# An eight-core audio tower: x loaded once, some turns by DMA, some keys in plain float, small steps by column, new orders

## The chip, the cores and the metric

The kernel runs on all 8 cores of one Trainium2 chip. The metric is the device time in microseconds of the slowest core, as the median of several runs. Each core handles 16 of the 128 sequences; the cores exchange nothing.

## The reference, cut to what matters

Every sequence is 250 x 256 floats. Two neighbouring time steps are fused, which gives T = 125 rows of C = 256 channels, and then a gelu with a skip branch, causal attention and a quantised gated inner layer follow:

```python
xp = x.reshape(B, T, 2, C)
fused = layernorm(einsum('btkc,ock->bto', xp, conv_w) + conv_b, ln1_g, ln1_b)
h = layernorm(gelu(fused + mean(xp, axis=2)), ln2_g, ln2_b)
n = layernorm(h)
scores = where(causal, n @ qk @ n.T / 16, -inf)
h = h + softmax(scores) @ n @ ov
n = layernorm(h)                       # the inner layer, F = 1024
gate = silu(act_quant(n) @ ternary(w_gate).T)
up = act_quant(n) @ ternary(w_up).T
h = h + act_quant(gate * up) @ ternary(w_down).T
```

act_quant rounds a row to 127 steps of its largest absolute value; ternary rounds a weight to -1, 0 or 1 times the mean absolute weight.

## The kernel before, in words

The 16 sequences of a core are 8 pairs. A step such as `conv:3` works on a pair and one such as `silu:5` on one sequence. Each of the four computing engines runs its steps in one row that is written out by hand in a table (`TENSOR_ORDER`, `VECTOR_ORDER`, `SCALAR_ORDER`, `GPSIMD_ORDER`, L31 to L116). Before a step, the engine waits for the semaphores of the steps whose results it reads or overwrites; nothing is reordered at run time. The queue of SyncE (SP) issues all loads in the order of `LOADS` (L123), and then the stores.

x is loaded twice. `xT` is the turned form (channels on partitions) for the products of `conv` (L931), and `x_rows` the plain form for the skip branch: GpSimd's `skip_sum` (L384) adds the two time steps of `x_sb`, `skip_shift` (L390 on GpSimd, L650 on DVE) adds the doubled ln1_b, and DVE's `add_skip` (L732) joins this with the scaled conv result. A layer norm is `stats`, `moments` (L665, L669), `var_eps`, `rstd` (a power on GpSimd, L372) and `shift` or a DVE `norm`.

For attention, `turn_h` (L942) transposes the normed rows of a pair on PE, `copy_hT` brings them to SBUF, `hT_hi` and `hT_lo` split them into two reduced-precision parts, and `make_aT` (n qk) and `make_v` (n ov) run three passes over those parts (L951). `make_scores` gives the scores in PSUM; DVE's `mask_scores` (L785) adds the causal mask, writes them to SBUF and keeps each row's maximum, `neg_max` (L792) scales it, `exp`, `turn_p`, `make_pv` and `add_att` (L802, or `att_scale` and a GpSimd add) finish.

The inner layer quantises a pair (`q_max`, `q_top`, `q_inv`, `q_scale`, `q_round`), transposes it on PE (`turn_q`, L1007) and copies it (`copy_qT`). Then come, for each sequence, `make_gate` and `make_up` (L1016), `silu` (L580), `times_up` (L838), `u_max` (L843), `u_top`, `u_inv`, `u_scale`, `u_round` (L446), `turn_u` (eight PE transposes, L1037), `copy_uT` (L587), `down` (L1046) and `add_ffn`. The rounding leaves a whole number in the lower 16 bits of a float, and the PE turn moves those bits as bf16:

```python
def rounded(values):
    return values.bitcast(BF16).rearrange("p (c two) -> p c two", two=2)[:, :, 0]
```

The PSUM results other than gate and up share a ring of four banks, taken in turn.

## Time and profile before

| | |
|---|---|
| median of 3 runs | 169.91 us (169.83 to 176.68) |
| the profiled execution's own time | 169.15 us |
| its span, slowest core | 167.4 us |
| spans of all cores | 165.3 to 167.4 us |
| mean granted TensorE clock of that core | 0.939 |
| packets of DMA | 15.28 MB |

The span runs from the first to the last instruction of the slowest core; the time of the execution holds 1.75 us more. Busy time counts an engine's instructions, waits not. A row of the line view gives the busy time of a group, the mean duration of one instruction, and the idle time that the engine had just before the group. An idle engine costs nothing where another is the bound.

### The profile page before, as it was taken

The page shows a single profiled execution, that of the slowest core. Times are in us where ns is not written, and L with a number is a line of the kernel's source. Part 1 is how long each engine was busy: PE and PEld are TensorE (multiplying, and loading weights), DVE is VectorE, ACT ScalarE, POOL GpSimd, SP SyncE. Part 2 cuts the span into 40 slices and gives each one's busy share as a digit, 9 for nine tenths or more (in the row PEclk, how much of TensorE's full clock was granted, in tenths as well). Part 3 has the DMA queues.
Part 4 walks back from the last instruction along what each step waited for, and adds up shares of the span by engine and source line. Part 5 has one row for each costly group of instructions (what it writes and reads, how often), then busy time and mean ns, then how long its engine had stood idle before and what let it go on. Part 6 is the DMA issues. An engine that isn't in the chain of part 4 may idle for free.

```text
span 167.4 us, 3140 instructions; the slowest of 8 cores (165.3 to 167.4 us)
## 1 busy us (share of the span) xinstructions
PE 140.3 (84%) x910; PEld 115.8 (69%) x910; DVE 134.5 (80%) x368; ACT 111.8 (67%) x220; POOL 124.0 (74%) x215
## 2 busy tenths in 40 slices
...
GB/s 98 191 206 273 217 231 265 224 244 404 310 250 185 28 2 0 6 0 0 0 0 4 0 0 2 6 0 0 4 24 39 0 61 6 28 33 65 61 35 150
DMA packets 5370, 15.28 MB, mean 91 GB/s; under 512 B 797, under 2 KB 1431, under 8 KB 4970
## 3 DMA queue, kind: packets, MB, share of 16 engines
...
q14 instruction: 9, 0.07, 0.1%
...
## 4 chain that ended last, share of the span: by engine, by line
PE 45%; DMA 15%; POOL 10%; DVE 9%; SPq 8%; issue 8%; ACT 3%; DVEq 0%; ACTq 0%; POOLq 0%
DMA x_sb<-in_x_rows 15%; PE ring L951 10%; PE ring L1046 7%; PE up_ps L1016 6%; PE gate_ps L1016 6%; PE ring L981 5%; PE ring L1037 4%; POOL rstd L372 3%; SPq L323 3%; PE ring L931 3%; SPq L315 2%; POOL attn_lo L406 2%; PE ring L998 2%; DVE u_max L843 1%; DVE stats L665 1%
## 5 line engine op out<-in xcount | busy, mean ns | idle before, releaser
L931 PE MATMUL ring<-conv_sb,xT 128*125 128x256 f32 x128 | 37.0, 443 | 9.8 <-DMA xT<-in_x_turned 6.8
L931 PEld LDWEIGHTS ring<-conv_sb,xT 128*125 128x125 f32 x128 | 26.9, 220 | 15.8 <-DMA xT<-in_x_turned 7.7
L384 POOL TENSOR_TENSOR x_sb<-x_sb 125x512 f32<-125x512 f32 x8 | 10.9, 1357 | 22.2 <-DMA x_sb<-in_x_rows 22.2
L372 POOL TENSOR_TENSOR rstd<-var_eps,neg_half 125x2 f32<-125x2 f32 x24 | 18.9, 790 | 1.1 <-DVE var_eps L685 0.4
L838 DVE TENSOR_TENSOR u<-u,up_ps 125x1024 f32<-125x1024 f32 x16 | 19.3, 1207 | 0.0
L843 DVE TENSOR_REDUCE u_max<-u 125x1 f32<-125x1024 f32 x16 | 19.2, 1202 | 0.1
L580 ACT ACTIVATE u<-gate_ps,step_gate 125x1024 f32<-125x1024 f32 x16 | 17.8, 1115 | 1.6 <-PE gate_ps L1016 1.6
L446 POOL TENSOR_SCALAR u<-u,u_scale 125x1024 f32<-125x1024 f32 x15 | 16.9, 1128 | 0.4
L1016 PE MATMUL up_ps<-w_tern,qT 128*125 128x512 bf16 x64 | 16.5, 380 | 0.4 <-issue 0.4
L1046 PE MATMUL ring<-w_tern,uT 128*125 128x256 bf16 x128 | 16.6, 273 | 0.1
L1016 PE MATMUL gate_ps<-w_tern,qT 128*125 128x512 bf16 x64 | 16.5, 380 | 0.0
L1046 PEld LDWEIGHTS ring<-w_tern,uT 128*125 128x125 bf16 x128 | 14.2, 137 | 1.6 <-issue 0.6
L481 ACT ACTIVATE rows<-rows 125x512 f32<-125x512 f32 x3 | 1.9, 630 | 19.1 <-DVE rows L732 19.1
L440 POOL TENSOR_SCALAR n<-n,q_scale 125x256 f32<-125x256 f32 x16 | 9.6, 607 | 4.5 <-DVE q_scale L823 4.2
L951 PE MATMUL ring<-hT_hi,attn_lo 128*128 128x250 f32 x32 | 7.7, 325 | 5.6 <-issue 2.1
L981 PE MATMUL ring<-hT,aT 128*125 128x125 f32 x64 | 9.5, 296 | 2.7 <-ACT aT L537 2.7
L587 ACT ACTIVATE uT<-ring 128x1000 bf16<-128x1000 int16 x11 | 10.9, 1009 | 0.8 <-PE ring L1037 0.3
L981 PEld LDWEIGHTS ring<-hT,aT 128*125 128x125 f32 x64 | 8.5, 206 | 3.5 <-ACT aT L537 3.1
L1016 PEld LDWEIGHTS up_ps<-w_tern,qT 128*125 128x125 bf16 x64 | 8.0, 137 | 3.9 <-issue 0.6
L732 DVE SCALAR_TENSOR_TENSOR rows<-rows,rstd,x_sb 125x256 f32<-125x256 f32 x16 | 9.9, 632 | 0.9 <-POOL rstd L372 0.6
L1037 PEld LDWEIGHTS ring<-ident_b,u 125*128 125x128 bf16 x128 | 8.1, 98 | 3.7 <-issue 1.7
L414 POOL TENSOR_TENSOR hT_lo<-hT,hT_hi 128x500 fp32r<-128x500 f32 x7 | 9.2, 1316 | 1.8 <-ACT hT_hi L531 1.0
...
## 6 DMA issues: line engine op xcount, KB each, us to landing
...
xT<-in_x_turned SPq DMA_DIRECT2D x7, 500.0 KB, 18.5
...
conv_sb<-in_conv_w SPq DMA_DIRECT2D x2, 256.0 KB, 5.6
vec<-in_vectors SPq DMA_DIRECT2D x2, 256.0 KB, 11.9
```

The costliest lines, as they stand in the source:

```text
L372: pool.tensor_tensor(rstd[k][0:T, pair(p)], var_eps[k][0:T, pair(p)], neg_half[0:T, :], ALU.pow).then_inc(signal(f"rstd_{k}", p), 1)
L384: pool.tensor_tensor(x_sb[0:T, pair(p), 0:C], x_sb[0:T, pair(p), 0:C], x_sb[0:T, pair(p), C:2 * C], ALU.add).then_inc(signal("skip_sum", p ...
L446: pool.tensor_scalar(values, values, u_scale[0:T, i:i + 1], ROUNDER, ALU.mult, ALU.add).then_inc(signal("u_round", i), 1)
L580: act.activation(u[0:T, i % UBUFS, :], gate_ps[0:T, :], ACT.Silu, scale=step_gate[0:T, i:i + 1]).then_inc(signal("silu", i), 1)
L838: dve.tensor_tensor(u[0:T, i % UBUFS, :], u[0:T, i % UBUFS, :], up_ps[0:T, :], ALU.mult).then_inc(signal("times_up", i), 1)
L843: dve.tensor_reduce(u_max[0:T, i:i + 1], u[0:T, i % UBUFS, :], AX_X, ALU.max, apply_absolute_value=True).then_inc(signal("u_max", i), 1)
L931: pe.matmul(dst, xT[:, PAIR * p + n, j, :], conv_sb[:, j, :], start=(j == 0), stop=False)
L951: last = pe.matmul(dst, lhsT_of(lhsT, d), rhs_of(rhs, d), start=(k == 0 and d == 0), stop=(k == len(passes) - 1 and d == CC - 1))
L981: last = pe.matmul(dst[0:T, n * T:(n + 1) * T], aT[:, p % 2, e, n * T:(n + 1) * T], hT[:, p % 2, e, n * T:(n + 1) * T], start=(e == 0), st ...
L1016: last = pe.matmul(dst[0:T, hh * FH:(hh + 1) * FH], qT[:, (i // PAIR) % 2, c * PAIR + i % PAIR, 0:T], wT[:, c, hh * FH:(hh + 1) * FH], sta ...
L1037: last = pe.transpose(bf16_bank(dst, FC)[:, j, 0:T], rounded(u[0:T, i % UBUFS, j * P:(j + 1) * P]), ident_b[0:T, 0:T])
L1046: last = pe.matmul(dst[0:T, 0:C], uT[:, i % 2, j, 0:T], wdT[:, j, :], start=(j == 0), stop=(j == FC - 1))
```

## The change

**x once.** The load of x_rows goes. `sum_x` adds the two time steps and the doubled ln1_b in the turned form (`zx`; on DVE two instructions for 5 pairs, on GpSimd three for 3 pairs), PE's new step `turn_x` transposes it, and `add_skip` reads the result in PSUM. ln1_b is now a column vector, and the conv bias is spread over 64 partitions instead of 128.

```diff
-            def skip_sum(p):
-                pool.wait_ge(loaded[f"x{p}"], X_LOADED)
-                pool.tensor_tensor(x_sb[0:T, pair(p), 0:C], x_sb[0:T, pair(p), 0:C], x_sb[0:T, pair(p), C:2 * C],
-                                   ALU.add).then_inc(signal("skip_sum", p), 1)
...
+            def sum_x(p):
...
+                for c in range(CC):
+                    last = dve.scalar_tensor_tensor(out=zx[:, p % ZX_BUFS, :, c, :], in0=xT[:, pair(p), c, :],
+                                                    scalar=b1_cols[:, c:c + 1], in1=xT[:, pair(p), CC + c, :],
+                                                    op0=ALU.add, op1=ALU.add)
...
+            def turn_x(p):
...
+                        last = pe.transpose(dst[0:T, n * C + c * P:n * C + (c + 1) * P],
+                                            zx[:, p % ZX_BUFS, n, c, :], ident[:, :])
```

**Turns by DMA.** q of the pairs 2 to 5 and u of the sequences 0, 2, 5, 7, 8 and 9 are no longer turned on PE. `q_int` and `u_int` take the rounding constant off and write bf16, and SP issues a DMA transpose:

```diff
+            def u_int(i):
+                act.wait_ge(*done("u_round", i))
+                act.wait_ge(*u16_free(i))
+                act.activation(u16[0:T, u16_slot(i), :], u[0:T, i % U_BUFS, :], ACT.Copy,
+                               bias=-ROUNDER).then_inc(signal("u_int", i), 1)
...
+            def turn_u(i):
+                sp.wait_ge(*done("u_int", i))
+                if i >= UT_BUFS:
+                    sp.wait_ge(*done("down", i - UT_BUFS))
+                sp.dma_start_transpose(uT[:, i % UT_BUFS, :, :], u16[:, u16_slot(i), :]).then_inc(u_turned(i)[0], 16)
```

**Keys in plain float.** For the pairs 3, 4 and 5 `hT_hi` and `hT_lo` do not exist; `make_aT` and `make_v` are four products each of the unsplit hT with qk or ov.

**Scores.** The mask is added by PE, as a product of the identity with a bf16 mask ahead of the scores. `copy_aT` carries the factor 1/16, `neg_max` is one negated row maximum of a pair straight from PSUM, and `exp` reads PSUM:

```diff
-                dve.tensor_tensor_reduce(probs[0:T, i % (2 * PAIR), :],
...
+                pe.matmul(dst[0:T, 0:PAIR * T], ident_b[0:T, 0:T], mask_b[0:T, :], start=True, stop=False)
...
+                dve.tensor_reduce(neg_max[0:T, pair(p)],
+                                  bank_of["make_scores", p][0:T, 0:PAIR * T].rearrange("p (n t) -> p n t", n=PAIR),
+                                  AX_X, ALU.max, negate=True).then_inc(signal("neg_max", p), 1)
```

**Small steps.** On DVE, steps over the two columns of a pair are written as two instructions of one column with a per-row scalar, and the floor of `q_top` is a 257th column that `q_max` reads along:

```diff
-                dve.tensor_scalar(q_scale[0:T, pair(p)], q_inv[0:T, pair(p)], QUANT_TOP, None,
-                                  ALU.mult).then_inc(signal("q_scale", p), 1)
...
+                for i in seqs(p):
+                    last = dve.tensor_scalar(q_scale[0:T, i:i + 1], q_inv[0:T, i:i + 1], QUANT_TOP, None, ALU.mult)
```

**Buffers and orders.** u has 6 buffers instead of 4, uT, hT and ffn 3 instead of 2; each step names its PSUM bank (`conv:2/0`); WARMUPS is 11 instead of 6. All four tables are new, and SP has one for turns and stores. A step may stand on another engine than before: DVE gets 6 more stats_2, 2 scale_2, 1 h_finish, 4 add_att, 2 copy_v, 1 copy_pT, 1 u_round, and loses 4 norm_a, 2 norm_3, 1 h_scale, 2 h_shift, 2 hT_hi, 1 hT_lo, 3 skip_shift, 3 copy_uT. One line of SP's table:

```diff
+SYNC_ORDER = """
+    turn_q:2 turn_q:3 turn_u:0 turn_q:4 turn_q:5 turn_u:2 turn_u:5 turn_u:7 turn_u:8 turn_u:9 store:1 store:2
```

SP, the first loads, before (in_x_rows is the plain x, in_x_turned the turned one, vec the broadcast vectors):

```order
L299 DMA conv_sb<-in_conv_w 128x512
L318 DMA xT<-in_x_turned 128x500
L299 DMA conv_sb<-in_conv_w 128x512
L318 DMA xT<-in_x_turned 128x500
L302 DMA vec<-in_vectors 128x256
L315 DMA xT<-in_x_turned 128x1000
L323 DMA x_sb<-in_x_rows 112x1024
L323 DMA x_sb<-in_x_rows 13x1024
L302 DMA vec<-in_vectors 128x512
L315 DMA xT<-in_x_turned 128x1000
L323 DMA x_sb<-in_x_rows 112x1024
L323 DMA x_sb<-in_x_rows 13x1024
```

and after:

```order
L367 DMA conv_sb<-in_conv_w 128x512
L369 DMA bias_c<-in_bias 64x256
L393 DMA xT<-in_x_turned 128x500
L367 DMA conv_sb<-in_conv_w 128x512
L372 DMA b_cols<-in_b 128x2
L393 DMA xT<-in_x_turned 128x500
L374 DMA vec<-in_lns 128x256
L389 DMA xT<-in_x_turned 128x1000 x2
L377 DMA vec<-in_lns 128x512
L380 DMA qk_sb<-in_qk 128x512
L382 DMA ov_sb<-in_ov 128x512
L389 DMA xT<-in_x_turned 128x1000 x2
```

The loads of x_sb are gone, and qk and ov moved ahead of the fourth pair's x.

PE, from the scores of a pair to the second product of the inner layer, before (L981 scores, L1007 turn_q, L998 make_pv, L1016 gate and up, L951 the three passes, L942 turn_h):

```order
L981 MATMUL ring<-hT,aT 125x125 x4
L1007 MATMUL ring<-ident_b,n 128x125 x4
L998 MATMUL ring<-v_sb,pT 125x256 x2
L1016 MATMUL gate_ps<-w_tern,qT 125x512 x4
L951 MATMUL ring<-hT_hi,attn_lo 128x250 x2
L951 MATMUL ring<-hT_lo,attn_hi 128x250 x2
L951 MATMUL ring<-hT_hi,attn_hi 128x250 x2
L951 MATMUL ring<-hT_hi,attn_lo 128x250 x2
L951 MATMUL ring<-hT_lo,attn_hi 128x250 x2
L951 MATMUL ring<-hT_hi,attn_hi 128x250 x2
L942 MATMUL ring<-ident,hn 128x125 x4
```

and after (L1264 scores with L1261 the mask, L1293 turn_q, L1311 gate and up, L1202 turn_h, L1282 make_pv, L1221 make_aT in plain float, L1274 turn_p):

```order
L1293 MATMUL ring<-ident_b,n 128x125 x4
L1261 MATMUL ring<-mask_b,ident_b 125x250
L1264 MATMUL ring<-hT,aT 125x125 x4
L1311 MATMUL up_ps<-w_tern,qT 125x512 x4
L1202 MATMUL ring<-ident,hn 128x125 x4
L1311 MATMUL gate_ps<-w_tern,qT 125x512 x4
L1282 MATMUL ring<-v_sb,pT 125x256 x2
L1221 MATMUL ring<-hT,qk_sb 128x250 x4
L1274 MATMUL ring<-ident,probs 125x125 x2
L1293 MATMUL ring<-ident_b,n 128x125 x4
L1311 MATMUL gate_ps<-w_tern,qT 125x512 x4
```

Up stands ahead of gate for the first sequence, and the product of qk is a single group of four.

ScalarE, its first steps, before (L481 and L487 are gelu, L524 the copies of ov and qk, L493 the squares):

```order
L481 ACT_TABLE_LOAD
L481 ACTIVATE rows<-rows 125x512
L524 CAST attn_hi<-ov_sb 128x512
L524 CAST attn_hi<-qk_sb 128x512
L487 ACTIVATE rows,y_sum<-rows 125x256 x2
L493 ACTIVATE x_sb,sq_sum<-rows,neg_mean 125x256 x2
L481 ACTIVATE rows<-rows 125x512
L498 ACTIVATE hn<-rows,shifta,rstda 125x256 x2
```

and after (L607 the copies of qk and ov, L617 and L622 gelu, L611 the absolute weights):

```order
L607 ACT_TABLE_LOAD
L607 CAST attn_hi<-qk_sb 128x512
L617 ACT_TABLE_LOAD
L617 ACTIVATE rows<-rows 125x512
L607 CAST attn_hi<-ov_sb 128x512
L617 ACTIVATE rows<-rows 125x512
L611 ACTIVATE u,w_abs<-w_raw 128x2048 x2
L622 ACTIVATE rows,y_sum<-rows 125x256 x2
```

The copy of qk now stands ahead of the first gelu, and the weights' absolute sums moved up by several steps.

## Rows read from the trace of the kernel before

**Rows 1.** The head of the page and its part 1: busy us, share, instructions.

```profile
span 167.4 us, 3140 instructions; the slowest of 8 cores (165.3 to 167.4 us)
...
PE 140.3 (84%) x910; PEld 115.8 (69%) x910; DVE 134.5 (80%) x368; ACT 111.8 (67%) x220; POOL 124.0 (74%) x215
```

**Rows 2.** Windows of core 2: us, busy PE, PEld, DVE, ACT, POOL, PEclk, DMA share, GB/s.

```profile
0.00:10.00 10.00, 5.61 (x19) 4.76 (x20) 0.08 (x1) 1.28 (x1) 1.75 (x14) 0.87 0.70 142
10.00:20.00 10.00, 8.88 (x41) 6.99 (x40) 4.40 (x12) 0.00 (x0) 3.38 (x4) 0.96 1.02 244
20.00:40.00 20.00, 14.16 (x57) 11.28 (x56) 15.25 (x50) 8.00 (x22) 11.38 (x14) 0.87 1.02 261
40.00:56.00 16.00, 11.15 (x45) 9.13 (x45) 13.16 (x41) 11.88 (x20) 15.14 (x21) 0.74 0.86 249
56.00:94.40 38.40, 33.43 (x228) 30.13 (x226) 33.84 (x101) 30.28 (x79) 35.61 (x46) 0.96 0.01 2
94.40:163.00 68.60, 66.06 (x521) 52.78 (x522) 66.78 (x166) 60.40 (x101) 56.60 (x118) 1.00 0.07 22
163.00:167.40 4.40, 0.98 (x8) 0.74 (x8) 0.97 (x2) 0.00 (x0) 0.13 (x1) 1.00 0.50 152
```

**Rows 3.** The chain that ended last, in order of time: start us, us, what.

```profile
15.43 24.61 DMA x_sb<-in_x_rows
```

**Rows 4.** Who waited for whom: us in total, times, longest us.

```profile
POOL x_sb L384 <- DMA x_sb<-in_x_rows: 22.2, 6, 12.9
...
ACT rows L481 <- DVE rows L732: 19.1, 3, 18.4
```

**Rows 5.** Groups of DVE by form: busy us, mean ns, idle before.

```profile
L732 DVE SCALAR_TENSOR_TENSOR rows<-rows,rstd,x_sb 125x256 f32<-125x256 f32 x16 | 9.9, 632 | 0.9 <-POOL rstd L372 0.6 <-issue 0.3
...
L785 DVE CUSTOM_DVE_ANT_0 probs<-ring,mask 125x125 f32<-125x125 f32 x16 | 4.2, 276 | 0.7 <-PE ring L981 0.7
...
L802 DVE SCALAR_TENSOR_TENSOR rows<-ring,p_inv,rows 125x256 f32<-125x256 f32 x6 | 2.7, 474 | 0.0
...
L792 DVE TENSOR_SCALAR neg_max<-s_max 125x2 f32<-125x2 f32 x8 | 2.6, 327 | 0.0
...
L785 DVE DVE_READ_ACCUMULATOR2_ANT s_max<- 125x1 f32 x16 | 1.3, 79 | 0.0
```

**Rows 6.** Small steps of DVE, by source line: ns min/median/max, first and last start us.

```profile
L823 DVE TENSOR_SCALAR q_scale<-q_inv x8: 144/164/853, 82.1 to 147.6; 125x2 f32<-125x2 f32 x8
...
L854 DVE RECIPROCAL u_inv<-u_top x16: 122/157/165, 98.8 to 160.0; 125x1 f32<-125x1 f32 x16
```

**Rows 7.** Groups of GpSimd by form, columns as in rows 5.

```profile
L372 POOL TENSOR_TENSOR rstd<-var_eps,neg_half 125x2 f32<-125x2 f32 x24 | 18.9, 790 | 1.1 <-DVE var_eps L685 0.4
...
L384 POOL TENSOR_TENSOR x_sb<-x_sb 125x512 f32<-125x512 f32 x8 | 10.9, 1357 | 22.2 <-DMA x_sb<-in_x_rows 22.2
```

**Rows 8.** A group of ScalarE by form.

```profile
L587 ACT ACTIVATE uT<-ring 128x1000 bf16<-128x1000 int16 x11 | 10.9, 1009 | 0.8 <-PE ring L1037 0.3 <-PE ring L1046 0.2 <-issue 0.2
```

**Rows 9.** Pieces of the chain on PE: start us, us, what.

```profile
55.66 1.73 PE ring L931 x8
...
101.27 0.43 PE ring L942 x4
...
101.70 1.41 PE ring L951 x12
...
103.11 0.46 PE ring L1037 x8
```

**Rows 10.** DMA issues: count, KB each, median us to landing.

```profile
xT<-in_x_turned SPq DMA_DIRECT2D x7, 500.0 KB, 18.5
...
conv_sb<-in_conv_w SPq DMA_DIRECT2D x2, 256.0 KB, 5.6
```

**Rows 11.** The issues of the stores, by tile: ns min/median/max, first and last start.

```profile
L334 SPq DMA_DIRECT2D out_rows<-rows x18: 316/375/1092, 124.3 to 165.2; - x18
```

**Rows 12.** The product with up, by source line: ns min/median/max, first and last start.

```profile
L838 DVE TENSOR_TENSOR u<-u,up_ps x16: 1186/1208/1222, 94.4 to 157.3; 125x1024 f32<-125x1024 f32 x16
```

More of the change, by code:

```diff
@@ new lines @@
+    q_steps:0 add_skip:14 add_skip:15 shift_3:1 q_scale:0 add_att:4 moments_2:6 add_att:5 neg_max:3 stats_3:5
+    stats_a:9 stats_a:8 moments_a:4 stats_3:4 moments_3:2 stats_2:14 var_eps_3:2 q_max:1 shift_a:4 stats_2:15
+    copy_v:5 copy_qT:0 q_inv:1 scale_2:13 neg_max:5 scale_2:12 inv_sum:3 h_finish:6 moments_2:7 stats_a:12 q_max:2
+    inv_sum:5 stats_a:13 add_att:7 moments_a:6 add_att:6 stats_3:6 stats_3:7 times_up:0 moments_3:3 q_inv:2
+    shift_a:6 u_max:0 add_att:10 times_up:1 add_att:11 stats_a:14 stats_a:15 neg_max:4 moments_a:7 hT_hi:6
@@ L78 @@
+    down_step:12 copy_uT:15 down_step:15 copy_uT:14 add_ffn:13 add_ffn:15 add_ffn:14
 """
 SCALAR_ORDER = """
[L80 to L83 removed]
```

1089 lines of the change are left out of this document (666 added, 423 removed).

## The prediction

> **What bounds the kernel now.** I read the page's head first: of a span of 167.4 us VectorE (DVE) is busy 134.5, PE 140.3, GpSimd 124.0, ScalarE 111.8 [rows 1]. No engine is full, so the question is where the idle time lies. The table of windows answers it [rows 2]. Up to 56 us the DMA engines are full and move some 250 GB/s, while DVE works 32.9 of 56 us (its first four windows, 0.08 + 4.40 + 15.25 + 13.16). From 94.4 us, where the first product of the inner layer is formed on DVE, to 163 us, DVE is busy 66.78 of 68.6 us and PE 66.06: both are wall to wall. Between, from 56 to 94.4, DVE has 4.6 us idle. So the first third is bound by loads and the pipeline's filling, the rest by DVE and PE together. The chain of waits says the same: one piece of 24.61 us is the transfer of x_sb [rows 3], and by the table of waits GpSimd sat 22.2 us before the sums of x and ScalarE 19.1 us before its first activations [rows 4].
>
> DVE's idle time adds up as 15.5 us before 20 us, 4.75 + 2.84 up to 56, 4.56 up to 94.4, 1.8 up to 163, and 3.4 in the tail, 32.9 together.
>
> **The change, part by part.**
>
> **Loads.** x_rows goes: 8 pairs x 125 rows x 1024 values x 4 bytes = 4.1 MB, and the broadcast vectors shrink by some 0.2 MB. What was moved up to 56 us is 13.06 MB (the sum of the first four windows, length times GB/s), so about 8.75 MB is left. Cumulated from the windows, the core had moved 1.42 MB at 10 us, 3.86 at 20 and 9.08 at 40 [rows 2]. Added in the new order of issues, first_xT1 is complete at 1.10 MB, xT4 at 4.07 MB and the last x at 8.75 MB, which by the same curve is about 9, 21 and 39 us; 13.0 MB took until 54 us. The loads end 15 us sooner. The gain is less than that, because DVE already worked through part of that time. What I take back: of the start, 3 us (the skip branch of pair 0 needs only first_xT and two small vectors, not x0; but ScalarE's first step is now the copy of qk, which lands at 2.78 MB, near 15.5 us, so that the first gelu, now behind a wait of 18.4 us and a table load [rows 4], moves from some 20 only to about 17.5); and of the 7.6 us idle between 20 and 56, 5.6, as five pairs are there by 21 us and each is over 5 us of DVE work. I keep 2.
>
> **DVE's load.** I work in means per instruction; where short steps follow each other they overlap, so that a sum of means is above the busy time it stands for. Gone: 16 mask steps at 276 + 79 ns, 5.7 us; the 8 steps neg_max<-s_max at 327, 2.6; 8 q_top of the same form, taken a little lower, 2.4 [rows 5]. add_skip read two SBUF tensors at 632 ns and now reads one of them from PSUM, as add_att does at 474 (PSUM, per-row scalar, rows): 16 x 158 = 2.5. Come: 8 row maxima over 250 PSUM elements, of which I take 0.36 each, between the mask step's 276 (125 elements) and add_att's 474 (256), 2.9 (bounds 2.2 and 3.8); 5 sum_x of two instructions like the 632 ns one, 6.3. The order tables move 18 large steps off DVE (norm_a 4, norm_3 2, h_scale 1, h_shift 2, hT_hi 2, hT_lo 1, skip_shift 3, copy_uT 3), about 0.65 each, 11.7, and 15 onto it (stats_2 6, scale_2 2, one h_finish, add_att 4, copy_v 2) with a u_round and a copy_pT, at about 0.5, 9.0. Small steps: some 2-column steps go elsewhere and the rest go by column, 5.0 less; three more pairs of moments_2, 1 more. Sum -5.7 - 2.6 - 2.4 - 2.5 - 11.7 - 5.0 + 2.9 + 6.3 + 9.0 + 1.0 = -10.7 of means, of which I count **-9 us** of busy time for the overlap, so 125.5 busy. The small steps are the least certain: the 2-column q_scale took 144 ns at best and 853 at worst, while the 1-column u_inv stayed within 122 to 165 [rows 6]. Split in columns each costs two short ones. Bounds for the small steps: +1 (two instead of one, nothing else) and -8.
>
> [...]
>
> **GpSimd** loses skip_sum, 8 x 1357 ns, and 5 skip_shift of nearly that size, some 17 us, two hT_lo, four add_att; it gains 3 sum_x of about 2.6 us, 6 q_scale, 14 small shift instructions of about 0.2, one q_int, one h_shift [rows 7]. Net about 12 us less, 112 of busy: no bound, and less in DVE's way. **ScalarE** trades 11 - 8 = 3 copy_uT of 1009 ns [rows 8] and 4 copy_qT for 6 u_int of the same size and 3 q_int; 4 att_scale and 6 squares with sums leave: about 4 us less. It hides beside DVE.
>
> **PE.** Pieces of the chain show undisturbed costs: conv 1.73 us for one sequence's 4 plain-float products (8 records), turn_h 0.43, one three-pass make 1.41 (12 products), turn_u 0.46 at most [rows 9]. turn_x adds 8 x 0.43 = 3.5 us. For pairs 3, 4 and 5 the three reduced-precision passes (1.41) become one plain-float pass of 4 products; conv's 4 products of the same width show 1.73, so 6 x 0.32 = +1.9. The mask product, as wide as one of those 12, adds 8 x 0.12 = 0.9. A q turn is half a u turn. Turns by DMA save 6 x 0.44 + 4 x 0.22 = 3.5. Net +2.8 on about 122 us of pure work: nothing in the first third, where PE waits; later it competes with DVE's gain, so I charge 1 us and keep 0 and 2.8 as ends.
>
> **Turns by DMA.** Ten DMA transposes on SP replace PE turn plus copy. No row shows one. The nearest: a 256 KB load lands 5.6 us after its issue in empty queues, a 500 KB one 18.5 in full ones [rows 10]; the last store ended 2.2 us after its issue (165.2 in a span of 167.4, [rows 11]). At that time of the kernel the queues are nearly empty (share 0.01 to 0.07, [rows 2]), so I take 4 us, between 2 and 5.6. In PE's order about five microseconds of other matmuls stand between turn_q:2's input and make_gate:4, and over ten between u_int:0 and down:0; behind u_int:9 hardly four. Cover is there for most; I charge 1 us, bounds 0 and 8 (ten times what exceeds the cover, at 5.6 us and one late queue). SP runs them in one row, so a late u_int holds the next q turn; behind it stand the stores, which wait for nothing else.
>
> **Sum.** Up to the first times_up, at 94.4 us before [rows 12], DVE has, counting the order by the same means, 54% of its work, 68.3 us of 125.5 (it was half, 66.7). Idle: 12.5 at the start, 2 in the loads, 4.5 after. 68.3 + 12.5 + 2 + 4.5 = 87.3 (was 94.4). Behind it: 57.2 + 1.8 + 3.4 = 62.4 (was 73.0), + 1 PE + 1 DMA turns = 64.4. Span 151.7 against 167.4. The profiled execution took 169.15, 1.75 more than its span, and the median of the runs is 169.91, 0.76 more: 151.7 + 2.5 = **154**.
>
> **Rivals.**
>
> *The load end is hidden anyway.* DVE is busy 0.86 of the windows 40 to 94 already, so the earlier x only lengthens queues of ready work and PE's order holds make_gate:0 behind as much attention work as before (60 us of pure PE work against 51). Then only DVE's 9 us less count: 169.9 - 9 = 161. Against it: 12.9 us of GpSimd's wait is one block at the start.
>
> *Everything packs.* DVE from 12.5 us on without a gap, tail 3.4: 12.5 + 125.5 + 3.4 + 2.5 = 144; with half of the inner gaps 147. For it: 66.78 of 68.6 in the last window shows that such orders can be kept. Against: the filling of a pipeline of four layer norms has chains of DVE and GpSimd steps (rstd 0.79 us each, [rows 7]).
>
> *The DMA turns are slow, and the kernel slower.* One mechanism: each transpose takes L on SP's queue, and down, make_gate, then silu and times_up wait in fixed order. About 5 us is covered; gain is 16 us, so with all ten late it decides from L = 5 + 16/10, about 6.6 us; at 8 us, less than half of the loaded landing, it gives 154 + 10 x 3 - 8 (the part of the turns with ten us of cover) = 176. For it: 18.5 us landing in full queues. Against: queues are empty then.
>
> [...]
>
> *It does not do what it says:* orders made for other durations than the chip's, so that each engine waits in turn. With DVE at the 0.86 of its windows 40 to 94 behind the first times_up too, where I took 57.2 of 59 us, that stretch takes 57.2 / 0.86 = 66.5 us, 7.5 more than forecast: 161.5. For it: no row shows the turns by DMA around which the new order is built. Against: the last windows of before are kept at 0.97 by an order of the same kind [rows 2].
>
> **Numbers.** Forecast 0.57 (own range 150 to 158), hidden load end 0.15, orders that don't fit 0.12, packed 0.10, slow turns 0.06. 80% lies in 147 to 164. Faster by over 2% (about what a measurement can tell from no change), below 166.5: all but the slow turns and a little of two rivals, 0.92; within 2% 0.03; slower 0.05.
>
> **What would show it.** DMA full only to about 39 us; first gelu near 17.5; DVE busy near 125 and idle under 13 us before 20 us; first times_up near 87; add_skip near 474 ns; 2.5 us or less of PE waiting behind transposes. Wrong would make it: transposes of over 6 us, a first times_up later than 92, or DVE's sum above 130.

## The result, and the profile of the changed kernel

| | before | changed |
|---|---|---|
| median of the runs | 169.87 us | 151.62 us |
| ratio, 95% interval | | 0.892, 0.884 to 0.900 |
| profiled execution, own time | 169.15 us | 151.04 us |
| its span | 167.4 us | 149.0 us |
| first product with up on DVE | 94.4 us | 84.1 us |

The forecast was 154.0 us (147 to 164). In one of the four executions one die ran at a clock of 0.82 to 0.85 and took 168.72 us; the ratio leaves it out, and the ratios below leave out the like.

The head of the page, to be held against [rows 1]:

```profile
span 149.0 us, 3065 instructions; the slowest of 8 cores (145.1 to 149.0 us)
...
PE 139.7 (94%) x872; PEld 113.8 (76%) x872; DVE 126.9 (85%) x367; ACT 107.5 (72%) x197; POOL 110.4 (74%) x215
```

Its windows, columns as in [rows 2]:

```profile
0.00:10.00 10.00, 8.16 (x34) 6.83 (x35) 2.87 (x6) 1.28 (x1) 2.32 (x15) 1.00 0.75 133
10.00:20.00 10.00, 8.99 (x43) 6.57 (x41) 4.58 (x14) 1.40 (x2) 6.54 (x8) 1.00 0.99 303
20.00:40.00 20.00, 17.97 (x72) 13.22 (x72) 17.70 (x59) 12.34 (x24) 14.04 (x24) 0.91 0.65 221
40.00:56.00 16.00, 16.00 (x113) 14.12 (x113) 15.02 (x51) 11.52 (x24) 13.74 (x17) 1.00 0.01 2
56.00:84.10 28.10, 27.18 (x164) 23.31 (x162) 26.91 (x103) 24.25 (x58) 19.27 (x35) 1.00 0.00 1
84.10:145.50 61.40, 61.11 (x454) 49.68 (x453) 59.35 (x137) 56.73 (x92) 54.52 (x118) 1.00 0.24 60
145.50:149.00 3.50, 0.30 (x3) 0.05 (x1) 0.48 (x1) 0.00 (x0) 0.00 (x0) 1.00 0.51 155
```

The loads end near 34 us, the stretch from 40 to 56 us moves nothing, and PE is busy in all of it, where before it had 11.15 of 16 us at a granted clock of 0.74 [rows 2]. Of the 18.4 us that the span lost, 10.3 lie ahead of the first product with up (the first line below, against [rows 12]) and 8.1 behind it (149.0 - 84.1 = 64.9 for 73.0).

Source lines of DVE and ScalarE in the changed kernel: ns min/median/max, first and last start.

```profile
L1083 DVE TENSOR_TENSOR u<-u,up_ps x16: 1186/1220/1222, 84.1 to 137.5; 125x1024 f32<-125x1024 f32 x16
...
L883 DVE TENSOR_SCALAR shifta<-mva,rstda x14: 194/202/208, 37.4 to 85.6; 125x1 f32<-125x1 f32 x14
...
L617 ACT ACTIVATE rows<-rows x6: 620/630/637, 20.5 to 72.9; 125x512 f32<-125x512 f32 x6
```

Groups of DVE by form, columns as in [rows 5]:

```profile
L917 DVE SCALAR_TENSOR_TENSOR rows<-rows,rstd,ring 125x256 f32<-125x256 f32 x16 | 7.2, 472 | 4.4 <-issue 3.0 <-PE ring L1191 1.4
...
L828 DVE SCALAR_TENSOR_TENSOR zx<-xT,b_cols 128x250 f32<-128x250 f32 x10 | 4.3, 468 | 0.1
...
L1001 DVE TENSOR_REDUCE neg_max<-ring 125x2 f32<-125x250 f32 x8 | 3.2, 405 | 0.0
```

add_skip takes 472 ns where it took 632 [rows 5]; the sum of x 468, where 632 had been assumed; the row maximum 405, where 360 had.

The transposes by DMA, at SP: issue in ns, then the time from issue to landing.

```profile
L409 SPq DMA_TRANSPOSE uT<-u x6: 1217/1217/1268, 102.7 to 133.2; - x6
...
DMA to landing us min/median/max: 2.8/2.8/2.8
...
L403 SPq DMA_TRANSPOSE qT<-q x4: 1174/1179/1297, 94.1 to 113.5; - x4
...
DMA to landing us min/median/max: 2.3/2.4/2.9
```

### The profile page after: what moved, and what is told of

Same layout as the page of the kernel before. It is cut to its first block, busy times and chain, and to the rows that moved or that the text cites. A ratio compares the mean times of both kernels' runs of the same rounds, so it can differ in the third digit from the quotient of the medians.

```text
span 149.0 us, 3065 instructions; the slowest of 8 cores (145.1 to 149.0 us)
## 1 busy us (share of the span) xinstructions
PE 139.7 (94%) x872; PEld 113.8 (76%) x872; DVE 126.9 (85%) x367; ACT 107.5 (72%) x197; POOL 110.4 (74%) x215
## 4 chain that ended last, share of the span: by engine, by line
PE 60%; DVE 9%; DMA 8%; POOL 7%; ACT 6%; issue 3%; SPq 3%; DVEq 0%; ACTq 0%; POOLq 0%
PE ring L1179 11%; PE ring L1210 9%; PE ring L1332 9%; DMA qk_sb<-in_qk 8%; PE up_ps L1311 8%; PE gate_ps L1311 7%; PE ring L1282 3%; PE ring L1302 3%; PE ring L1264 3%; ACT L617 2%; POOL rows L511 2%; POOL rows L516 2%; PE ring L1182 2%; PE ring L1202 2%; DVE stats L845 2%
## 5 line engine op out<-in xcount | busy, mean ns | idle before, releaser
L1179 PE MATMUL ring<-conv_sb,xT 128*125 128x256 f32 x128 | 33.3, 404 | 2.9 <-DVE rows L908 2.0
L1179 PEld LDWEIGHTS ring<-conv_sb,xT 128*125 128x125 f32 x128 | 23.7, 196 | 8.0 <-DVE rows L908 2.2
L1311 PE MATMUL up_ps<-w_tern,qT 128*125 128x512 bf16 x64 | 16.5, 380 | 0.4 <-DVE qT L1070 0.4
L1311 PE MATMUL gate_ps<-w_tern,qT 128*125 128x512 bf16 x64 | 16.5, 380 | 0.0
L845 DVE BATCH_NORM_STATS2 stats<-rows 125x6 f32<-125x256 f32 x28 | 11.4, 415 | 2.5 <-ACT rows L617 2.3
L460 POOL TENSOR_SCALAR zx<-xT,b_cols 128x250 f32<-128x250 f32 x6 | 5.5, 921 | 10.1 <-DMA xT<-in_x_turned 10.1
L607 ACT CAST attn_hi<-qk_sb 128x512 fp32r<-128x512 f32 x1 | 0.6, 617 | 16.6 <-DMA qk_sb<-in_qk 16.6
L633 ACT ACTIVATE hn<-rows,shifta,rstda 125x256 f32<-125x256 f32 x16 | 8.9, 594 | 3.8 <-DVE shifta L883 3.8
L1311 PEld LDWEIGHTS gate_ps<-w_tern,qT 128*125 128x125 bf16 x64 | 8.2, 137 | 4.0 <-issue 0.8
L917 DVE SCALAR_TENSOR_TENSOR rows<-rows,rstd,ring 125x256 f32<-125x256 f32 x16 | 7.2, 472 | 4.4 <-issue 3.0
L1311 PEld LDWEIGHTS up_ps<-w_tern,qT 128*125 128x125 bf16 x64 | 8.1, 137 | 3.5 <-issue 0.6
L511 POOL TENSOR_TENSOR rows<-rows,vec 125x512 f32<-125x512 f32 x5 | 6.9, 1388 | 4.7 <-ACT rows L633 4.7
L586 POOL TENSOR_TENSOR rows<-ffn,rows 125x256 f32<-125x256 f32 x12 | 8.7, 739 | 1.4 <-ACT ffn L749 1.3
L633 ACT ACTIVATE n<-rows,shift,rstd 125x256 f32<-125x256 f32 x14 | 8.2, 609 | 0.3 <-POOL shift L503 0.3
```

The costliest lines, as they stand in the source:

```text
L511: pool.tensor_tensor(rows[0:T, pair(p), :], rows[0:T, pair(p), :], both(g2), ALU.mult).then_inc(signal("h_scale", p), 1)
L633: act.activation(dst, src, ACT.Identity, bias=shift[k][0:T, i:i + 1], scale=rstd[k][0:T, i:i + 1]).then_inc(signal(f"norm_{k}", i), 1)
L845: dve.bn_stats(stats[k][0:T, i, :], src).then_inc(signal(f"stats_{k}", i), 1)
L1179: pe.matmul(dst, xT[:, PAIR * p + n, j, :], conv_sb[:, j, :], start=(j == 0), stop=False)
L1311: last = pe.matmul(dst[0:T, hh * FH:(hh + 1) * FH], qT[:, p % Q_BUFS, (i % PAIR) * CC + c, 0:T], wT[:, c, hh * FH:(hh + 1) * FH], start=(c ...
```

## The experiments

All but the third row start from the changed kernel. Each price is the difference of two ratios (to the run's own executions of the kernel before) times 169.4 us; the intervals of the two ratios together make it uncertain by 1 us, or a little more in the last runs. The control is the changed kernel itself.

| run | ratio, 95% interval | price, us | first product with up, us |
|---|---|---|---|
| changed kernel again | 0.8886, 0.8851 to 0.8922 | 0 | 84.4 |
| loads of x by rows back | 0.9668, 0.9620 to 0.9717 | +13.2 | 97.0 |
| kernel before, x once | 0.9769, 0.9725 to 0.9812 | -3.9 against before | 91.5 |
| same loads, behind all others | 0.8914, 0.8847 to 0.8981 | +0.5 | 83.0 |
| small steps by pair | 0.9017, 0.8989 to 0.9045 | +2.2 | 85.9 |
| all keys plain | 0.9053, 0.9021 to 0.9086 | +2.8 | 85.9 |
| 48 products more on PE | 0.9061, 0.9011 to 0.9111 | +3.0 | 83.0 |
| 3 row maxima more on DVE | 0.9004, 0.8955 to 0.9053 | +2.0 | 83.5 |
| every DMA turn twice | 0.8974, 0.8935 to 0.9014 | +1.5 | 84.4 |
| first gelu first | 0.8807, 0.8767 to 0.8847 | -1.3 | 83.7 |
| gelu and root first | 0.8940, 0.8880 to 0.9000 | +0.9 | 84.9 |
| and two more turns by DMA | 0.9235, 0.9213 to 0.9257 | +5.9 | 82.7 |

**The control.**

> The changed kernel as it is, on the chip that the next three run on, so that each can be held against it. Both theories: the time measured before, about 151.5 us (0.89 of the kernel before). If it differs by more than 0.5% from that, the differences of the others are taken from this run and not from the earlier one.

150.32 us and 0.8886, as expected within its interval.

**What the loads were worth, from both sides.** First the loads put back:

```diff
-LOADS = ("conv_w0", "bias", "first_xT0", "conv_w1", "b1", "first_xT1", "ln1", "xT1", "xT2", "ln2", "qk", "ov",
-         "xT3", "xT4", "w_raw0", "w_raw1", "w_raw2", "xT5", "xT6", "xT7")
+LOADS = ("conv_w0", "bias", "first_xT0", "conv_w1", "b1", "first_xT1", "ln1", "xT1", "x0", "xT2", "x1", "ln2",
+         "x2", "qk", "ov", "xT3", "x3", "xT4", "x4", "w_raw0", "w_raw1", "w_raw2", "xT5", "x5", "xT6", "x6",
+         "xT7", "x7")
...
+for r0, r1 in ROWS:
+    sp.dma_start(dst, x_rows[p, r0:r1, :]).then_inc(loaded[name], 16)
```

> The changed kernel with the loads of x by rows put back at their former places among the loads: ten more transfers of 4.3 MB together, whose data nobody reads; three blocks of absolute values, two of the ternary weights and three gelus of the feed-forward wait for them only because they land in the buffers of these. Theory (the loads bounded the first third): the stream of loads ends at 52 to 56 us again rather than at 37 to 39, DVE and PE have idle time before 56 us again, the first times_up goes from 84.1 us to 89 to 92 us, and the time is 156.5 to 159.5 us, so 5 to 8 us more than the changed kernel. Rival (the end of the loads was hidden anyway, and the gain is the work taken off DVE and the clock): the first times_up moves by less than 2 us, and the time stays below 153.5 us.

(The transfers were in fact sixteen, and HBM reads rose by 4.1 MB.) The price is 13.2 us, in the theory's direction and beyond its bounds; the last of the weights landed at 44.5 us, and the first product with up came at 97.0. Its table of waits (us in total, times, longest us) has

```profile
ACT attn_hi L615 <- DMA qk_sb<-in_qk: 23.1, 1, 23.1
...
ACT u L620 <- DMA w_raw<-in_w_gate: 6.1, 1, 6.1
...
PE ring L1181 <- ACT u L620: 5.5, 1, 5.5
```

where the changed kernel has 16.6 us for qk, 1.5 for a weight (w_up) and none of PE for ScalarE here: qk and w_gate came later, and PE stood 5.5 us before the product that sums up the absolute weights. No wait is put down to the rows of x themselves, so it is what stands behind them in the queue that came late.

Then the kernel before without them. Its sum has the same size but adds other rows than the reference's, so its output is not the reference's:

```diff
-pool.wait_ge(loaded[f"x{p}"], X_LOADED)
-pool.tensor_tensor(x_sb[0:T, pair(p), 0:C], x_sb[0:T, pair(p), 0:C], x_sb[0:T, pair(p), C:2 * C],
...
+halves = xT[0:T, pair(p), :, :].rearrange("p n j t -> p n (j t)")
+pool.tensor_tensor(x_sb[0:T, pair(p), 0:C], halves[:, :, 0:C], halves[:, :, 240:240 + C],
```

> The kernel before without its loads of x by rows: its sum of the skipped rows reads the turned x, already on chip, in a tensor_tensor of the same size on POOL; the values of the skip branch are then other rows than the reference's. Nothing else of the change is in it, and its orders are the old ones. Theory (the loads bounded the first third of the kernel before): the weights land 10 to 15 us earlier, POOL no longer waits 22 us for rows, the idle time of DVE between 20 and 94 us shrinks, the first times_up goes from 94.4 to 87 to 91 us, and the time falls by 4 to 8 us, to 161.5 to 165.5 us (0.95 to 0.975 of the kernel before). Rival (the end of the loads was hidden, so what putting them back cost in the changed kernel, 14 us, was its new orders' lack of slack): less than 2 us of change, 0.99 or more.

3.9 us less, just short of the 4 to 8 expected, though the first product with up at 91.5 us lies outside its bounds, and far from the 13.2. The windows cut at the first product with up show where each time lies (columns as in [rows 2]). The changed kernel; the same with the loads back; the kernel before with x once:

```profile
0.00:84.10 84.10, 78.29 (x419) 64.06 (x419) 67.07 (x230) 50.79 (x106) 55.91 (x98) 0.98 0.36 105
84.10:149.00 64.90, 61.40 (x455) 49.73 (x453) 59.83 (x138) 56.73 (x92) 54.52 (x118) 1.00 0.25 65
```

```profile
0.00:97.00 97.00, 82.64 (x419) 66.41 (x419) 67.67 (x231) 51.03 (x106) 56.98 (x98) 0.91 0.50 133
97.00:162.10 65.10, 61.37 (x454) 49.75 (x453) 59.59 (x138) 56.67 (x92) 54.56 (x118) 0.99 0.26 65
```

```profile
0.00:91.50 91.50, 74.31 (x382) 63.99 (x382) 70.36 (x202) 51.25 (x120) 68.10 (x98) 0.89 0.35 99
91.50:164.30 72.80, 67.01 (x528) 53.50 (x528) 67.67 (x168) 60.32 (x101) 56.69 (x118) 1.00 0.10 30
```

| ahead of / behind the first product with up, us | x by rows loaded too | x loaded once |
|---|---|---|
| old work and orders | 94.4 / 73.0 | 91.5 / 72.8 |
| new work and orders | 97.0 / 65.1 | 84.1 / 64.9 |

(Each entry is of one profile. In the table of runs the first product with up varies from 83.0 to 84.4 us where the front is unchanged, and by 2.2 us, 84.9 and 82.7, between the last two runs, whose fronts are the same.) Behind it the loads are worth nothing (0.2 us in both rows), and all else together 7.9 in both columns. DVE's busy time there fell by 7.9 us (67.7 [rows 2] to 59.8) and PE's by 5.6 (67.0 to 61.4); how the 7.9 divides among the scores, the turns, the buffers and the orders is open, since no run takes these out one by one. Ahead of it the two parts need each other: the loads alone give 2.9 us, the rest alone costs 2.6, together they give 10.3. With the loads back, PE does the same 419 recorded products in the front; it is idle 14.4 us there instead of 5.8, and busy 82.6 instead of 78.3, since the granted clock is 0.91 instead of 0.98. So the 12.9 us are 8.6 of waiting and 4.3 of slower clock. In the old kernel without the loads GpSimd and DVE are both close to full from 40 us to the first product with up (46.8 and 46.4 of 51.5 us), and PE is idle 17.2 us of the front: the earlier x met the old chain of GpSimd and DVE steps. That this chain is what held it is read from the windows, not tested.

Is it the bytes or their place? The same loads behind all others:

```diff
-         "xT3", "xT4", "w_raw0", "w_raw1", "w_raw2", "xT5", "xT6", "xT7")
+         "xT3", "xT4", "w_raw0", "w_raw1", "w_raw2", "xT5", "xT6", "xT7", "x4", "x3", "x0", "x1", "x2", "x5",
+         "x6", "x7")
```

> The changed kernel with the same loads of x by rows as in the run that cost 14 us, but behind all other loads in SP's queue: the same bytes, which now delay no other load (two of the three ternary weights and six gate activations wait for them because they land in their buffers). Theory (the price of the loads was the late landing of the turned x and of the weights behind them, not the bytes or their packets): DMA is busy until 50 to 54 us, the first times_up stays within 1 us of 84 us, and the time is within 1.5 us of the changed kernel. Rival (DMA traffic beside the compute, or the later end of the stream of loads as such, costs): 5 us or more on top.

+0.5 us, with DMA busy to about 50 us and the first product with up at 83.0. The bytes cost nothing that shows; what costs is that needed data lands late behind them.

**Small steps by pair.**

```diff
-for i in seqs(p):
-    last = dve.tensor_scalar(var_eps[k][0:T, i:i + 1], mv[k][0:T, i, 1:2], LN_EPS, None, ALU.add)
+last = dve.tensor_scalar(var_eps[k][0:T, pair(p)], mv[k][0:T, pair(p), 1], LN_EPS, None, ALU.add)
```

(and so for the shift, the negative mean and the quantizers' scales; the shift becomes a `scalar_tensor_tensor` of two SBUF tensors in this, and the one-column `u_scale` and `down_step` a `tensor_tensor`)

> The changed kernel with DVE's small steps over a pair of sequences in one instruction again (shift, variance plus epsilon, the quantizers' scales) as in the kernel before, half as many instructions. Theory (the form of the step set its length, and DVE bounds with PE from 56 us on): the two-column steps take 0.15 to 0.85 us with their mean near 0.4 us, where the column steps take 0.14 to 0.21 us each, so DVE is busy 1 to 6 us longer and the time rises by 1 to 4 us (152.5 to 155.5). Rival (the spread of the small steps is waiting that an instruction hides and that lay in DVE's idle time, or PE bounds alone): the time stays within 0.7 us of the changed kernel.

DVE was busy 129.7 us for the control's 127.1, and the price is 2.2 us: the theory. The run changes form and number of columns together, so it prices both. Source lines of this kernel:

```profile
L869 DVE TENSOR_SCALAR var_eps<-mv x3: 151/307/1224, 44.7 to 78.7; 125x2 f32<-125x2 f32 x3
...
L880 DVE SCALAR_TENSOR_TENSOR shifta<-mva,rstda x7: 144/162/960, 37.7 to 87.3; 125x2 f32<-125x2 f32 x7
```

and the timelines of DVE and of GpSimd around the longest of these (start us, us, idle before in brackets):

```profile
44.69 1.22 DVE L869 TENSOR_SCALAR var_eps<-mv 125x2 f32<-125x2 f32 x1
```

```profile
44.57 1.31 POOL L525 TENSOR_TENSOR hT_lo<-hT,hT_hi 128x500 fp32r<-128x500 f32 x1 [0.82 <-ACT hT_hi L666]
```

The step on two elements a row ended at 45.91 us, and GpSimd's large step at 45.88: it sat until that was over. The same holds for the four other steps over two columns that took 0.8 us or more up to 90 us: the negative mean (1.24 us, from 41.03) and three shifts (0.81, 0.97 and 0.96 us, from 63.91, 74.34 and 87.28) each ended within 0.03 us of the end of a GpSimd step of 1.27 to 1.80 us that had begun 0.3 to 0.6 us before it. In the changed kernel the same var_eps step, as two column steps, took 0.20 us together (from 43.66), inside a GpSimd step of 1.47 us (43.38 to 44.85).

**Does PE bound, or DVE?** Three runs add work to one or the other. First every key in plain float: all steps that make a high or a low half go from the tables, of which two lines of ScalarE's:

```diff
-    attn_hi:0 gelu:0 attn_hi:1 gelu:1 weight_abs:0 weight_abs:1 gelu_sum:4 gelu_sum:5 weight_abs:2 square_2:4
+    gelu:0 gelu:1 weight_abs:0 weight_abs:1 gelu_sum:4 gelu_sum:5 weight_abs:2 square_2:4
...
-    norm_a:1 norm_a:0 copy_hT:0 hT_hi:0 copy_aT:1 norm_2:6 norm_2:7 gelu:5 copy_v:1 copy_aT:0 norm_a:5 copy_v:0
+    norm_a:1 norm_a:0 copy_hT:0 copy_aT:1 norm_2:6 norm_2:7 gelu:5 copy_v:1 copy_aT:0 norm_a:5 copy_v:0
```

> The changed kernel with all ten keys in plain float: ScalarE's and the other copies of a high and a low half fall away (of h turned and of its product, for the sequences that still have them), and the products that go with them are done in plain float at the price of [rows 9], 0.32 us more on PE for each sequence. The attention scores are the same product, only rounded otherwise. Theory (PE and DVE are both full from about 56 us on, with PE the last to end): with the four or so sequences that change over, PE is busy 1 to 3.2 us longer and the time rises by 1 to 3 us (152.5 to 154.5). Rival (DVE and ScalarE bound, and the halves cost them more than PE gains): the time falls by 1 us or more, below 150.5 us.

Then 48 more products on PE, ahead of `down`:

```diff
+if i in dma_u:
+    for j in range(FC):
+        pe.matmul(dst[:, 0:P], ident_b[:, :], ident_b[:, :], start=True, stop=True)
```

> The changed kernel with eight further products of 128 columns in bfloat16 on PE ahead of each of the six projections down whose activations were turned by DMA, written into the bank that the projection then overwrites: some 2.5 to 4 us of work on PE, nothing on the others. Theory (PE, 94% busy, bounds the second half together with DVE): the time rises by 1.5 to 3.5 us, to 152 to 154 us. Rival (DVE and ScalarE alone set the pace from 80 us on, PE follows): less than 0.7 us.

And three more row maxima on DVE:

```diff
+if i in (2, 5, 8):
+    dve.tensor_reduce(sq_sum[0:T, i // 3:i // 3 + 1], u[0:T, i % U_BUFS, :], AX_X, ALU.max,
+                      apply_absolute_value=True)
```

> The changed kernel with three further row maxima over 1024 columns on DVE (125x1024, 1207 ns each in the profile of the changed kernel) behind those of sequences 2, 5 and 8, written where nobody reads: 3.6 us more on DVE, nothing elsewhere. More work on PE alone cost its full amount (2.6 to 3 us of work, 3 us of time). Theory (from 80 us on DVE and PE are both full, each waiting for the other's results in turn, so that either's surplus is paid in full): the time rises by 2.8 to 3.8 us. Rival (PE alone bounds, and DVE has about 2 us of slack behind it): 0 to 1.5 us.

All plain: it was five pairs that changed over, ten sequences, 3.2 us by 0.32 each. PE is busy 142.7 us for the control's 139.6, the price is 2.8, although ScalarE lost 3.7 us and GpSimd 9.2 us of work: neither gained anything that shows. The 48 products came at a pace of 0.45 us for eight (112.13 to 112.58 in the timeline), so 2.7 us of work, and cost 3.0 us. The three row maxima are 3.6 us of work and cost 2.0, between theory and rival. So PE's surplus is paid in full within the uncertainty, and DVE's at least in part: here about half, with 1 us of uncertainty on it, and in the run by pair 2.2 us of time for 2.6 of busy time. The windows agree: between 84.1 and 145.5 us DVE has 2.0 us of slack (59.35 of 61.40), PE 0.3 (61.11).

**The turns by DMA.**

```diff
+sp.dma_start_transpose(spare[:, slot, 0:blocks, :], src).then_inc(spared[slot], 16)
 sp.dma_start_transpose(uT[:, i % UT_BUFS, :, :], u16[:, u16_slot(i), :]).then_inc(u_turned(i)[0], 16)
```

> The changed kernel with each of its ten transposes by DMA preceded in SP's queue by a second one of the same size, from the same source into a spare tile that nobody reads. Theory (the transposes are short and lie in the shadow of other sequences' work): each turned q or u lands about 1.2 to 4 us later (SP's issue of 1.2 us and the landing of 2.4 to 2.8 us), the ten together cost 0 to 1.5 us, so 150.3 to 152 us. Rival (PE waits behind them nearly as it is): 5 us or more, above 155 us.

+1.5 us for ten more. A turned u landed 4.5 us after its issue at most, and the only wait of PE that the table puts down to a transpose is 0.6 us. That is the theory, at its upper end. The other way, two more sequences turned by DMA (on top of the run on the start of the pipeline below, which cost 0.9):

```diff
-    make_pv:7/0 make_up:7 down:0/3 make_gate:8 turn_u:3/2 make_up:8 turn_u:4/1 make_gate:9 down:1/0 make_up:9
-    make_gate:10 turn_u:6/3 down:3/2 make_up:10 make_gate:11 down:2/0 down:4/1 turn_q:6/3 make_up:11 make_gate:12
+    make_pv:7/0 make_up:7 down:0/3 make_gate:8 turn_u:3/2 make_up:8 make_gate:9 down:1/0 make_up:9
+    make_gate:10 down:3/2 make_up:10 make_gate:11 down:2/0 down:4/1 turn_q:6/3 make_up:11 make_gate:12
...
-    norm_3:12 copy_uT:4 silu:10 u_int:5 copy_uT:6 silu:11 norm_3:15 norm_3:14 ffn_scale:2 u_int:7 ffn_scale:3
+    norm_3:12 u_int:4 silu:10 u_int:5 u_int:6 silu:11 norm_3:15 norm_3:14 ffn_scale:2 u_int:7 ffn_scale:3
...
-    turn_q:2 turn_q:3 turn_u:0 turn_q:4 turn_q:5 turn_u:2 turn_u:5 turn_u:7 turn_u:8 turn_u:9 store:1 store:2
+    turn_q:2 turn_q:3 turn_u:0 turn_q:4 turn_q:5 turn_u:2 turn_u:4 turn_u:5 turn_u:6 turn_u:7 turn_u:8 turn_u:9
+    store:1 store:2
```

> As the run before it in this job, with the activations of sequences 4 and 6 turned by DMA as well: 16 transposes of about 55 ns each off PE (0.9 us), two copies of 1.0 us on ScalarE replaced by two conversions of 1.1 us, two more issues of 1.2 us on SP, whose landings come some 4 us after the conversion, just as the projections down want them. Theory (PE's work is paid in full, and so is what it is spared): 0.5 to 1 us less than that run. Rival (the landing comes too late for the projections, or DVE, as full as PE, holds the time): no gain, or up to 1 us slower.

5.0 us slower than the run that it builds on, worse than either expectation. The timeline of PE (start us, us, idle before in brackets):

```profile
124.83 1.03 PE L1311 MATMUL gate_ps<-w_tern,qT 128*125 128x512 bf16 x4
129.47 1.94 PE L1332 MATMUL ring<-w_tern,uT 128*125 128x256 bf16 x8 [3.61 <-issue]
131.20 1.91 PE L1311 MATMUL up_ps<-w_tern,qT 128*125 128x512 bf16 x4
132.91 1.91 PE L1332 MATMUL ring<-w_tern,uT 128*125 128x256 bf16 x8
134.61 1.14 PE L1311 MATMUL gate_ps<-w_tern,qT 128*125 128x512 bf16 x4
```

and SP's line of these transposes:

```profile
L409 SPq DMA_TRANSPOSE uT<-u x8: 1217/1228/2222, 101.3 to 138.4; - x8
...
DMA to landing us min/median/max: 2.8/2.8/4.1
```

PE stood 3.6 us before down:6. Its u was converted by 122.9 us, but turn_u:6 stands in SP's row behind turn_u:5, which waits for down:2 to give back its buffer; that one was issued at 123.1 with an issue of 2.06 us, so the next began only at 125.3. The longest landing of the line, 4.1 us, is this one's: it was there at 129.4, just ahead of down:6 at 129.47. Then three groups of products took 1.9 us each where the same take 1.03, some 2.6 us more. The fault is the place of the two turns in SP's row; of the turns themselves the run says only what one that is late costs, 3.6 + 2.6 = 6.2 us.

**The start of the pipeline.** Two orders altered, first one, then both:

```diff
-    attn_hi:0 gelu:0 attn_hi:1 gelu:1 weight_abs:0
+    gelu:0 attn_hi:0 attn_hi:1 gelu:1 weight_abs:0
```

> The changed kernel with ScalarE's first gelu ahead of its copy of the attention weights' high half, the instruction that sat 16.6 us until the attention weights had landed (the first gelu then started at 20.5 us). Theory (the start of the pipeline is on the path): the first gelu starts at 16 to 18 us, when the skip sum of the first pair is there, DVE's first stats start 2 to 3 us earlier, and the time falls by 1 to 2.5 us, to 148 to 149.5 us. In the run with all keys in plain float, which has no such copy, the gelu already stood first, and the time rose with PE's load. Rival (PE's queue bounds from 30 us on, and what starts earlier waits for PE): within 0.5 us.

```diff
-    sum_x:1 var_eps_1:0 rstd_1:0 sum_x:2 attn_lo:0
+    var_eps_1:0 rstd_1:0 sum_x:1 sum_x:2 attn_lo:0
```

> The changed kernel with two orders altered: ScalarE's first gelu ahead of its copy of the attention weights (the run that did this alone gained 0 to 1 us), and POOL's variance and reciprocal root of the first pair ahead of its sum of x for the second pair. In the profile of the changed kernel that sum waits 10.1 us for its x and then takes 3.0 us, and DVE waits 2.8 us for the root behind it. Theory (the start of the pipeline is on the path): the first gelu starts at 16.5 to 18 us where it started at 19.8 and 20.5, and the time falls by 1.5 to 2.5 us against the changed kernel. Rival (from 15 us on PE's own queue, the products of conv with the x that lands, sets the pace; PE has under 3 us of idle time left behind 15 us): the gelu starts early as said and the time falls by less than 1 us.

With the first alone the first gelu came at 19.8 us for 20.5, no more than it moves between profiles (19.0 in the run with 48 more products, which leaves the start alone). By ratio it gains 1.3 us, within the theory, by the medians of the one chip 0.6 (149.74 and 150.32), near the rival: it decides nothing. With both, the first gelu started 3.9 us earlier:

```profile
L617 ACT ACTIVATE rows<-rows x6: 614/630/634, 16.6 to 73.7; 125x512 f32<-125x512 f32 x6
```

and the time did not fall (+0.9, inside the uncertainty). That theory falls, and the rival's forecast came out: the start as such is not on the path. That PE's own queue is instead is read from the windows, where PE is the fullest engine. Only the version with the first order altered may be a little faster than the changed kernel; no other one tried is.

## Why the prediction came out as it did

**Loads.** The windows of the changed kernel around the end of the loads, columns as in [rows 2]:

```profile
28.00:30.00 2.00, 0.13 (x2) 0.00 (x0) 1.95 (x6) 1.30 (x1) 2.00 (x3) 0.99 0.99 332
30.00:36.00 6.00, 5.83 (x18) 4.21 (x18) 5.39 (x20) 4.59 (x12) 4.10 (x9) 0.72 0.50 198
36.00:40.00 4.00, 4.00 (x18) 3.10 (x19) 3.67 (x13) 2.28 (x6) 1.07 (x3) 1.00 0.01 2
```

At 332 GB/s the bytes of the middle window take 3.6 us, so they ended near 34 us for 39 forecast. The forecast read the new bytes off the old curve, and the loads that are left moved faster than that: 303 GB/s from 10 to 20 us for 244 [rows 2]. Of the 8.6 us of waiting expected (3 at the start, 5.6 up to 56 us) the windows show 3.0 (DVE idle 12.5 us before 20 us for 15.5) and 4.3 (3.3 from 20 to 56 for 7.6), and undoing it gives PE 8.6 us of idle time back. But the step "first gelu near 17.5" missed by 3 us. It took qk to land near 15.5 us, by its place in the bytes, and ScalarE had it at 18.6; and it left out GpSimd. The table of waits of the changed kernel has

```profile
ACT attn_hi L607 <- DMA qk_sb<-in_qk: 16.6, 1, 16.6
POOL zx L460 <- DMA xT<-in_x_turned: 10.1, 1, 10.1
...
DVE rows L917 <- issue: 3.0, 2, 2.8
```

The sum of x of the second pair, put ahead of the first pair's root in GpSimd's order, waited for its x, took 3 us, and add_skip waited behind it. The run with both orders altered showed that this miss is worth nothing that can be measured.

**The clock, the term that was missing.** The prediction put PE at nothing in the first third, "where PE waits". It didn't count what came with the waiting: from 40 to 56 us PE had 4.85 us idle and a granted clock of 0.74 before [rows 2], and no idle time and 1.00 in the changed kernel. The products of conv before and now, and those of the warming-up (busy us, mean ns, idle before):

```profile
L931 PE MATMUL ring<-conv_sb,xT 128*125 128x256 f32 x128 | 37.0, 443 | 9.8 <-DMA xT<-in_x_turned 6.8 <-issue 2.9
...
L1057 PE MATMUL ring<-ones 128*128 128x128 f32 x12 | 2.9, 434 | 1.0 <-POOL ones L339 1.0
```

```profile
L1179 PE MATMUL ring<-conv_sb,xT 128*125 128x256 f32 x128 | 33.3, 404 | 2.9 <-DVE rows L908 2.0 <-DMA xT<-in_x_turned 0.5 <-DMA conv_sb<-in_conv_w 0.4
...
L1343 PE MATMUL ring<-ones 128*128 128x128 f32 x22 | 5.1, 428 | 1.0 <-POOL ones L429 1.0
```

The same 128 products of conv kept PE busy 3.7 us less. (Products in a row overlap, 128 x 443 ns being 56.7 us for 37.0 busy, so the busy time counts here and not 128 times the mean.) The run with the loads back gives 4.3 us for the whole front. In the changed kernel one such slow stretch is left; PE's timeline:

```profile
27.00 1.14 PE L1191 MATMUL ring<-ident,zx 128*125 128x128 f32 x8
30.17 3.55 PE L1179 MATMUL ring<-conv_sb,xT 128*125 128x256 f32 x8 [2.03 <-DVE rows L908]
33.65 0.38 PE L1182 MATMUL ring<-bias_rows,bias_ones 64*125 64x256 f32 x1
33.96 1.99 PE L1179 MATMUL ring<-conv_sb,xT 128*125 128x256 f32 x8
```

Idle for 2.0 us, then eight products in 3.55 us, then the same eight in 1.99; the granted clock is 0.55 in a window over the 3.55 us (30.17 to 33.72) and 1.00 over the 1.99 (33.96 to 35.95). This wait cost itself and 1.6 us more. Not every wait did: in the kernel before eight such products took 3.68, 3.62 and 3.56 us behind 3.41, 2.32 and 1.51 us of idle time (at 7.32, 24.31 and 51.98 us), but 1.99 and 1.96 behind 1.10 and 1.43 (at 18.04 and 31.37); the next eight took 1.89 each time.

**The front, DVE or PE.** The sum was made on DVE: 68.3 of work, 12.5, 2 and 4.5 of idle time, 87.3. It came out as 67.1, 12.5, 3.3 and 1.2, 84.1. The term mis-sized is the 4.5 us that DVE had idle from 56 to 94.4 us and that I let stand. It shrank to 1.2, and PE became the fuller engine of the front: from 10 us to 84.1 PE is busy 70.1 of 74.1 us (78.29 - 8.16) and DVE 64.2 (67.07 - 2.87). That a sum on DVE alone came near is in part luck. Yet the front is not PE's alone, as the windows up to the first product with up show for the control, the small steps by pair and all keys plain:

```profile
0.00:84.40 84.40, 78.21 (x419) 63.96 (x419) 67.22 (x230) 50.89 (x106) 56.10 (x98) 0.98 0.37 105
```

```profile
0.00:85.90 85.90, 78.40 (x419) 63.91 (x419) 69.13 (x214) 50.74 (x106) 56.08 (x98) 0.98 0.34 103
```

```profile
0.00:85.90 85.90, 80.35 (x395) 65.05 (x396) 66.78 (x231) 46.73 (x100) 49.39 (x93) 0.96 0.34 103
```

1.9 us more on DVE and 2.1 more on PE made it 1.5 us longer each, little more than it varies between profiles.

**DVE's load.** 126.9 for 125.5: near, but by misses that offset each other. add_skip as forecast; the sums of x 1.6 us cheaper; row maxima 0.4 dearer; the clearing of padding, 1.9 us, left out. Of "5.0 us less" for the small steps the form alone is worth 2.6 of busy time, 2.2 of time. The rest would be the steps that went to GpSimd, which no run tried apart. The bound of -8 was the author's estimate, and no run shows it.

**PE.** Charged 1 us between bounds 0 and 2.8. PE's busy time fell by 0.6 us. The faster clock took 3.7 to 4.3 us off it, an estimate from conv's rows above and from the run with the loads back, so its work rose by 3.1 to 3.7 us. Of that, 2.2 us are the ten further products of the warming-up, which the sum left out; they run before 6 us, ahead of conv. The rest, 0.9 to 1.5 us, is near the charge. What the sum had wrong on PE is the clock that it left out. Behind 84 us "both are wall to wall" held: 64.4 was forecast and 64.9 measured. But DVE had 59.8 us of work there for 57.2 (and 5.1 idle for 5.2), and the 2 us charged for PE and the turns are not seen: two misses that cancel.

**Turns by DMA.** Taken at 4 us between 2 and 5.6; u lands in 2.8, q in 2.4. PE waited nowhere behind one for long enough to be listed. A u is twice a q, yet its issue took 1.22 us against 1.18 and its landing 0.4 us more.

**The rivals.** "The load end is hidden anyway" gave 161 by DVE's 9 us alone. For the changed kernel the 13.2 us of the loads put back refute it; in the old one, where the loads alone gave 3.9, it is half true. "Slow turns" needed 6.6 us; they took 2.8. "Orders that don't fit" would show between 40 and 84 us, where PE is busy 43.2 of 44.1. "Everything packs" (144 to 147) was the direction of the miss: the forecast was 2.4 us above the median, and the gaps of DVE from 56 to 84 us closed to 1.2 us.
